# Nodes pass of a graph network kernel: another cyclic order of the steps on all four engines

## What was changed

The steps of the nodes pass stay on their engines and keep their code. Their order within a period and the number of periods by which each lies behind change, on all four engines. Listed in the order of a period, with the number of periods behind in brackets:

- POOL before: gather of both tiles (0), power of the last norm (6), scale and shift 1 (0), scale and shift 2 (2), power of squares 3 (3). After: power of squares 3 (5), gather of tile 0 (0), scale and shift 1 (1), gather of tile 1 (0), scale and shift 2 (3), power of the last norm (6).
- ACT after: copy_turned 2 (3), relu 1 (0), copy_hidden (1), squares_of_pre (5), relu 2 (2), squares_of_product (3), copy_silu (4), silu (6), copy_turned 1 (0).
- PE after: multiply 2 (3), turn 3 (4), head (1), turn 2 (2), turn 1 (0), multiply 3 (4), hidden (0).
- DVE after: measure and aggregate 2 (3), add_out (8), add_last (6), gain (7), add_gathered 1 (1), add_skip (2), add_gathered 2 (3), add_beta (7), measure and aggregate 1 (0), second_state (2), scale_product (4). Before, add_skip (0) came last in the period, and add_last was 5 and add_out 7 periods behind.

DVE's loop over the groups starts one group later (two are written out ahead of it), and one more DVE period follows the last.

```diff
@@ -991,24 +991,24 @@
 
                 if type(i) is int and i == 0 and q == 0:
                     pool.wait_ge(sums_copied.sem, sums_copied.all("edges4"))
+                p = pair(i, q, 5)
+                if p is not None:
+                    power_of_squares(p, summed3, sum3, eps_added3, var3, rstd_ready3, rstd3)
                 p = pair(i, q, 0)
                 if p is not None:
                     gather_tile(p, 0)
+                p = pair(i, q, 1)
+                if p is not None:
+                    scale_and_shift(1, p)
                 p = pair(i, q, 0)
                 if p is not None:
                     gather_tile(p, 1)
+                p = pair(i, q, 3)
+                if p is not None:
+                    scale_and_shift(2, p)
                 p = pair(i, q, 6)
                 if p is not None:
                     power_of_squares(p, summed_l, sum_l, eps_added_l, var_eps_l, rstd_ready_l, rstd_l)
-                p = pair(i, q, 0)
-                if p is not None:
-                    scale_and_shift(1, p)
-                p = pair(i, q, 2)
-                if p is not None:
-                    scale_and_shift(2, p)
-                p = pair(i, q, 3)
-                if p is not None:
-                    power_of_squares(p, summed3, sum3, eps_added3, var3, rstd_ready3, rstd3)
 
             for q in range(NPAIR):
                 pool_period(0, q)
@@ -1307,33 +1307,33 @@
 
             def act_period(i, q):
 
-                p = pair(i, q, 1)
-                if p is not None:
-                    copy_turned(1, p)
                 p = pair(i, q, 3)
                 if p is not None:
-                    squares_of_product(p)
+                    copy_turned(2, p)
                 p = pair(i, q, 0)
                 if p is not None:
                     relu_of_norm(1, p)
                 p = pair(i, q, 1)
                 if p is not None:
                     copy_hidden(p)
-                p = pair(i, q, 2)
-                if p is not None:
-                    relu_of_norm(2, p)
-                p = pair(i, q, 6)
-                if p is not None:
-                    silu(p)
                 p = pair(i, q, 5)
                 if p is not None:
                     squares_of_pre(p)
                 p = pair(i, q, 2)
                 if p is not None:
-                    copy_turned(2, p)
+                    relu_of_norm(2, p)
                 p = pair(i, q, 3)
                 if p is not None:
+                    squares_of_product(p)
+                p = pair(i, q, 4)
+                if p is not None:
                     copy_silu(p)
+                p = pair(i, q, 6)
+                if p is not None:
+                    silu(p)
+                p = pair(i, q, 0)
+                if p is not None:
+                    copy_turned(1, p)
 
             for ph, period in zip(EDGE_PASSES, (edges1_period, edges2_period, edges3_period, edges4_period)):
                 if ph == "edges2":
@@ -1731,12 +1731,9 @@
                 p = pair(i, q, 3)
                 if p is not None:
                     multiply_pair(2, p, W_av0, scaled, 1)
-                p = pair(i, q, 1)
-                if p is not None:
-                    multiply_to_hidden(p)
                 p = pair(i, q, 4)
                 if p is not None:
-                    multiply_pair(3, p, W_av1, pre_ready, 2)
+                    turn(3, p)
                 p = pair(i, q, 1)
                 if p is not None:
                     multiply_by_head(p)
@@ -1746,9 +1743,12 @@
                 p = pair(i, q, 0)
                 if p is not None:
                     turn(1, p)
-                p = pair(i, q, 3)
-                if p is not None:
-                    turn(3, p)
+                p = pair(i, q, 4)
+                if p is not None:
+                    multiply_pair(3, p, W_av1, pre_ready, 2)
+                p = pair(i, q, 0)
+                if p is not None:
+                    multiply_to_hidden(p)
 
             for q in range(NPAIR):
                 pe_period(0, q)
@@ -2444,56 +2444,54 @@
                     copy_half(1, i)
                 if q == NPAIR - 1 and (type(i) is not int or i < NGROUPS - 1):
                     copy_half(0, i + 1)
+                p = pair(i, q, 3)
+                if p is not None:
+                    measure_state(2, p)
+                    aggregate_state(2, p)
+                p = pair(i, q, 8)
+                if p is not None:
+                    add_out(p)
+                p = pair(i, q, 6)
+                if p is not None:
+                    add_last(p)
+                p = pair(i, q, 7)
+                if p is not None:
+                    gain(p)
                 p = pair(i, q, 1)
                 if p is not None:
                     add_gathered(1, p)
-                p = pair(i, q, 7)
-                if p is not None:
-                    add_beta(p)
+                p = pair(i, q, 2)
+                if p is not None:
+                    add_skip(p)
                 p = pair(i, q, 3)
                 if p is not None:
                     add_gathered(2, p)
                 p = pair(i, q, 7)
                 if p is not None:
-                    add_out(p)
-                p = pair(i, q, 4)
-                if p is not None:
-                    scale_product(p)
-                p = pair(i, q, 2)
-                if p is not None:
-                    second_state(p)
+                    add_beta(p)
                 p = pair(i, q, 0)
                 if p is not None:
                     measure_state(1, p)
-                p = pair(i, q, 0)
-                if p is not None:
                     aggregate_state(1, p)
                 p = pair(i, q, 2)
                 if p is not None:
-                    measure_state(2, p)
-                p = pair(i, q, 2)
-                if p is not None:
-                    aggregate_state(2, p)
-                p = pair(i, q, 6)
-                if p is not None:
-                    gain(p)
-                p = pair(i, q, 5)
-                if p is not None:
-                    add_last(p)
-                p = pair(i, q, 0)
-                if p is not None:
-                    add_skip(p)
+                    second_state(p)
+                p = pair(i, q, 4)
+                if p is not None:
+                    scale_product(p)
 
             dve.wait_ge(sums_copied.sem, sums_copied.all("edges4"))
             copy_half(0, 0)
-            for q in range(NPAIR):
-                dve_period(0, q)
-            with dve.Fori(1, NGROUPS - 1) as i:
+            for i in (0, 1):
+                for q in range(NPAIR):
+                    dve_period(i, q)
+            with dve.Fori(2, NGROUPS - 1) as i:
                 for q in range(NPAIR):
                     dve_period(i, q)
             for i in (NGROUPS - 1, NGROUPS):
                 for q in range(NPAIR):
                     dve_period(i, q)
+            dve_period(NGROUPS + 1, 0)
 
 
 # ---- launch: one core; inputs and outputs as the reference has them ----
```

More of the change, by code:

```diff
@@ L2457, in dve_period @@
                 if p is not None:
-                    add_out(p)
+                    add_beta(p)
+                p = pair(i, q, 0)
+                if p is not None:
+                    measure_state(1, p)
+                    aggregate_state(1, p)
+                p = pair(i, q, 2)
+                if p is not None:
+                    second_state(p)
                 p = pair(i, q, 4)
@@ L2461, in dve_period @@
                     scale_product(p)
-                p = pair(i, q, 2)
-                if p is not None:
-                    second_state(p)
-                p = pair(i, q, 0)
-                if p is not None:
-                    measure_state(1, p)
-                p = pair(i, q, 0)
-                if p is not None:
-                    aggregate_state(1, p)
-                p = pair(i, q, 2)
-                if p is not None:
-                    measure_state(2, p)
-                p = pair(i, q, 2)
-                if p is not None:
-                    aggregate_state(2, p)
-                p = pair(i, q, 6)
-                if p is not None:
-                    gain(p)
-                p = pair(i, q, 5)
-                if p is not None:
-                    add_last(p)
-                p = pair(i, q, 0)
-                if p is not None:
-                    add_skip(p)
             dve.wait_ge(sums_copied.sem, sums_copied.all("edges4"))
             copy_half(0, 0)
-            for q in range(NPAIR):
-                dve_period(0, q)
-            with dve.Fori(1, NGROUPS - 1) as i:
+            for i in (0, 1):
+                for q in range(NPAIR):
+                    dve_period(i, q)
+            with dve.Fori(2, NGROUPS - 1) as i:
                 for q in range(NPAIR):
```

## The program it belongs to

```python
h = relu(layernorm(x));  x = x + h @ W_sparse(edge_weight, src, dst)      # layer 0
h = relu(layernorm(x));  x = x + (relu(gcn(h) @ W1 + b1)) @ W2 + b2       # layer 1
h = relu(layernorm(x));  x = x + leaky(segment_sum(w * h[col]) @ W + b)   # layer 2
h = relu(layernorm(x));  x = x + _gnn_layer(_gnn_layer(h, 0), 1)          # layer 3

def _gnn_layer(x, row, col, W, b, g, beta):
    agg = segment_sum(x[col], row) / max(deg, 1)
    h = (x + agg) @ W.T + b
    return silu(layernorm(h) * g + beta)
```

## Baseline

| what | value |
|---|---|
| median of 3 runs | 3948.72 us |
| profiled execution, its time / its span | 3950.71 us / 3948.9 us |
| busy over the span: PE, DVE, POOL, ACT | 88%, 73%, 64%, 62% |
| stretch 2500 to 3000 us (nodes pass): PE, DVE, POOL, ACT busy | 478.10, 400.58, 372.07, 361.67 us |
| same stretch: granted TensorE clock, DMA share, GB/s | 0.98, 0.48, 164 |
| a gather in the nodes pass, issue to landing, lowest / median / highest | 4.0 / 5.3 / 8.9 us |
| load of half a group's rows, issue to landing, median | 6.4 us |

### One profiled run, no edit

One profiled execution on the slowest core, in us unless ns is written; L12 is line 12 of the kernel. 1 busy time (PEld: TensorE's weight loads), 2 busy tenths in 40 slices (PEclk: granted clock), 3 DMA queues, 4 the chain that ended last, 5 costly groups with the idle time before them and its releaser, 6 DMA issues.

```text
span 3948.9 us, 74665 instructions
## 1 busy us (share of the span) xinstructions
PE 3482.7 (88%) x18571; PEld 2800.9 (71%) x18571; DVE 2870.9 (73%) x8719; ACT 2464.7 (62%) x5983; POOL 2542.4 (64%) x4055
## 2 busy tenths in 40 slices
PE   7995899996689976679969999999999999999998
PEld 6774677774478863358857777777878777777876
DVE  8998676765656656645548777877878787878887
ACT  6774566663456644434447777777777776777776
POOL 3443777876744437645547777777777777777775
PEclk9997999996689985589989999999999999999999
DMA  8200666666645548844434444454444544444442
GB/s 336 95 0 22 197 207 206 209 198 189 225 149 184 191 158 238 243 124 138 127 136 156 170 157 165 160 175 150 160 175 146 172 153 165 163 173 154 166 166 101
DMA packets 246996, 651.66 MB, mean 165 GB/s; under 512 B 48511, under 2 KB 113847, under 8 KB 230552
## 3 DMA queue, kind: packets, MB, share of 16 engines
q1 hardware_dynamic: 161880, 392.03, 28.3%
q0 software_dynamic: 85056, 258.98, 22.0%
HBM read 403.94 MB, written 246.96 MB: 165 GB/s over the span
## 4 chain that ended last, share of the span: by engine, by line
DMA 21%; issue 20%; PE 19%; POOL 17%; DVE 16%; ACT 3%; DVEq 1%; POOLq 1%; SPq 0%; ACTq 0%
DMA got<-table,node_now 13%; DMA got<-table,idx_now 5%; PE bank L1555 4%; PE bank L1698 4%; POOL left L785 3%; POOL got L953 3%; POOL rstd L968 3%; PE bank L1368 2%; DVE left L2406 2%; DVE W_mask L1863 2%; POOL rec_sorted L795 2%; PE bank L1518 1%; PE bank L1531 1%; PE bank L1686 1%; POOL shift L976 1%
## 5 line engine op out<-in xcount | busy, mean ns | idle before, releaser
L1698 PE MATMUL bank<-W_av,turned 128*128 128x256 f32 x3136 | 819.8, 391 | 2.1 <-DVE pre L2417 1.6
L1698 PEld LDWEIGHTS bank<-W_av,turned 128*128 128x128 f32 x3136 | 560.5, 195 | 121.2 <-issue 12.5
L953 POOL DMA_INDIRECT got<-table,node_now x392 | 467.3, 1192 | 114.6 <-issue 112.1
L854 POOL DMA_INDIRECT got<-table,idx_now x294 | 325.5, 1107 | 158.6 <-issue 74.0
L1686 PE MATMUL bank<-ident,left 128*128 128x128 f32 x2352 | 319.1, 282 | 104.5 <-DVE left L2385 79.7
L1725 PE MATMUL bank<-W_head,hidden 128*128 128x256 f32 x1568 | 393.1, 380 | 4.4 <-ACT hidden L1267 4.4
L1469 PE MATMUL bank<-W_mask,rows 128*128 128x256 f32 x1568 | 380.3, 386 | 0.0
L1686 PEld LDWEIGHTS bank<-ident,left 128*128 128x128 f32 x2352 | 267.1, 144 | 158.6 <-DVE left L2385 80.0
L1712 PE MATMUL bank<-turned,W_gcn 128*128 128x256 f32 x1568 | 372.9, 381 | 1.4 <-ACT turned L1248 1.4
L1248 ACT ACTIVATE turned<-bank 128x512 f32<-128x512 f32 x392 | 232.7, 594 | 150.6 <-PE bank L1686 150.3
L1712 PEld LDWEIGHTS bank<-turned,W_gcn 128*128 128x128 f32 x1568 | 283.7, 191 | 55.7 <-ACT turned L1248 2.0
(11 more groups left out here) (259 smaller groups left out, 8765.0 us busy)
## 6 DMA issues: line engine op xcount, KB each, us to landing
got<-in_x SPq DMA_DIRECT2D x196, 256.0 KB, 2.9
table<-skip SPq DMA_DIRECT2D x7, 5376.0 KB, 38.3
out<-got SPq DMA_DIRECT2D x28, 1024.0 KB
table<-got SPq DMA_DIRECT2D x28, 1024.0 KB, 5.5
rows<-out SPq DMA_DIRECT2D x28, 1024.0 KB, 6.4
out<-pre SPq DMA_DIRECT2D x28, 1024.0 KB
out<-got SPq DMA_DIRECT2D x28, 768.0 KB
table<-got SPq DMA_DIRECT2D x28, 768.0 KB, 4.1
```

Source lines behind the costliest of these rows:

```text
L854: nc.gpsimd.indirect_dma_start(rows[:, g, :] if ph == "edges1" else got_e[:, g, :], None, out if ph == "edges1" else cells, bass.IndirectO ...
L953: nc.gpsimd.indirect_dma_start(got[:, g, :], None, table, bass.IndirectOffsetOnAxis(ap=node_now[:, g, N_LAST:N_LAST + 1].bitcast(I32), axi ...
L1698: last = pe.matmul(o, turned[:, 2 * place + t, c * P:(c + 1) * P], weight[:, c, :], start=(c == 0), stop=(c == 1 and bias is None))
```

## A guess before measuring

TensorE was taken to bound the nodes pass, though not at its own pace. The sum: 3949 - 137 (gap) + 9 (fill and drain) + 28 (store) + 20 (small waits) = 3869 us, range 3828 to 3945 us.

## Timing with the edit

The edit cost 5.1% of the run time.

The changed kernel takes 4149.0 us (median of 4 runs, 4147.72 to 4150.91) against 3949.93 us for the kernel before on the same chip: 1.0506 times the time, 95% interval 1.0488 to 1.0524. It is 199 us slower.

What follows compares the result with a forecast made beforehand.

Steps and rivals of the forecast that it cites:

- TensorE could run at 8.97 us a period, and 137 us are to be had: Nodes pass: periods take 9.67 us, undisturbed TensorE 8.97; the gap, some 137 us in all, is the most a new order returns.
- The wait for the gather nearly vanishes: Each gather starts over a period before its first reader, `add_gathered` 1, so a landing even 5 us late is hidden.
- Much of the gap comes once a group: Load and store start together, the gather lands late, `add_skip` waits 4.16 us and TensorE idles 2.02 us behind it.
- VectorE needs about 8.2 us a period and the other two less: New orders followed by the profile's durations: VectorE about 8.2 us, two other engines less, so 8.97 us feasible, with thin slack.
- new small waits: Allowance for waits the new order adds in each period of the nodes pass: 0.1 us a period, 20 us.
- The store costs 1 us a group after slack: `add_skip` of pair 3 releases the store only some 6 us before `add_last` of pair 0 needs it ended: 28 us allowed.
- the strongest way to the other side: Store ends 11 us after the load's issue, `add_last` stalls VectorE 5 us a group: about 4000 us; chance of slower 0.13.
- One more period of fill and drain costs 9 us: Nodes pass: the change gives back one more period of fill and drain, adding 9 us.

## Looking back

### Why the prediction was wrong

The prediction was 3869 us, faster; measured were 4149 us, slower by 199. The main cause of the measured outcome: the new order laid small POOL operations under VectorE additions that read two operands from SBUF. POOL is held until such an addition ends, so that operations of 0.2 us take 0.6, and these stand in a loop of POOL and ScalarE that now takes 10.24 us and sets the ordinary period, where TensorE needs 8.97 us. A second cause is the store that `add_last` waits for once a group. Queuing that store ahead of the load brought the changed kernel from 4149 to 4079.25 us; letting five additions read one operand from an idle PSUM bank besides, which leaves that operand out of the sums but keeps every wait, size and place in the order, brought it to 3865.22 us. The holds under these additions thus cost 214 us with the store out of the way.

Point by point:

- TensorE could run at 8.97 us a period, and 137 us are to be had. This held as a bound: with both causes out of the way a period of the pass takes 9.17 us in its steady part, and the kernel is 284 us faster than as changed and 90 us faster than the kernel before beside it (3955.54 us).
- The wait for the gather nearly vanishes. This held: `add_skip` no longer waits for it (249.9 us before), and its new first reader waits 10.8 us, once.
- Much of the gap comes once a group, when load and store start together and a gather lands late. That it comes at few places of a group, with gathers that land late, is borne out by the trace of the kernel before: of the seven periods of a group, one for each pair of tiles, those that end with `add_skip` of pair 4 and of pair 6, where the gather was awaited longest, took 12.04 and 11.65 us on average, the others 8.26 to 9.31. With the short period after each, these two places hold 4.4 of the 4.9 us that a group took beyond 7 x 8.97. That the joint start of load and store makes it is not borne out: with the store moved ahead of the load in the kernel before, the time fell by 31 us only, and the total wait for the gather stayed (249.7 us), with 81.5 us of it now behind the store alone. And part of the 137 us was POOL being held already: the PSUM operand took 45 us off the kernel before, and its wait for the gather fell to 170.0 us.
- VectorE needs about 8.2 us a period and the other two less, so 8.97 us stays feasible. This is the step that failed. It added up each engine by the durations that the old order had shown, and did not close the loop POOL, ScalarE, POOL. Those durations belong to the old alignment: `var` of power of squares 3 had a median of 195 ns there and 653 ns after the change, with the same operands. By the lengths without collision the loop would be 10.24 - (0.46 + 0.37 + 0.45) = 8.96 us, an estimate from the chain of waits for `var`, one `var_eps` and one `shift`. It had no slack against 8.97 us, so every hold in it lengthens the period. The run with both edits showed 9.17 us, with one `var_eps` still held for 0.21 us by an instruction with two SBUF operands that had not been changed. What was missing was over 1 us a period, where the sum allowed 0.1 us of new small waits.
- The store costs 1 us a group after slack. This was mis-sized: `add_last` waits 4.9 us for it on average. Queuing the store first saves 70 us as the kernel stands (2.5 us a group) and 146 us when the additions do not collide (5.2 us a group). The stall had been named as the strongest way to the other side, with 5 us a group, and it came: the store ended 12.4 us after the load's issue, where 11 had been reckoned. But the 70 us gained by its removal are the smaller part of the loss.
- One more period of fill and drain costs 9 us. This was not seen: the span outside the 195 periods from the first `add_skip` to the last was 2062.6 us before and 2060.2 us after.

The Trainium skill states the mechanism on the page SBUF — State Buffer, section "Who interferes with whom": a VectorE instruction with two SBUF inputs contends with a GpSimd instruction that reads SBUF. This trace agrees: 0.65 us against 0.19 for the same operation, under the same addition, once that takes one operand from PSUM.

What stays open: the PSUM operand frees all of POOL's operations under five additions at once, so how much each of the held operations costs alone was not tried. Whether the loop or TensorE would set the period with no hold at all was not run either; 8.96 and 8.97 us are too close to tell. Moving `squares_of_product` ahead of relu 2, with the store queued first, broke the loop but made other collisions (3984.39 us), so it settles nothing about the loop by itself. And no run takes from the kernel before the late landing of its gathers alone.

### What to carry to other kernels

When steps are reordered, follow each loop that runs through several engines and back to its start, and compare its length with the period, and not only the sum of each engine: this one closed between POOL and ScalarE, which were busy for only 76% and 63% of the stretch from 2500 to 3000 us. Do not carry the length of a POOL operation from one order to another; look at which VectorE instruction it will lie under, and keep POOL steps that are waited for away from additions with two SBUF operands, or take one operand from PSUM where it can stand there (in these runs the bank held none of the kernel's data). Where a step is moved later, ask also which transfers it releases and who waits for them: here the room between a store's issue and the addition that needs it ended went from 18.8 us (2991.88 to 3010.66 in the kernel before) to 7.0 (3030.23 to 3037.22 after), and the store took 11.85.

### What the runs showed of the hardware

An addition of 128x512 f32 with two SBUF operands (0.69 us) holds a POOL operation of 128x2 that starts under it until it ends: 0.58 to 0.65 us against 0.18 to 0.21. A SCALAR_TENSOR_TENSOR of 128x256 with two SBUF tensors does so too (0.42 us against 0.21), and it and two such additions in a row held one for 1.64 us. The issue of an indirect gather, whose indices lie in SBUF, is held as well: 1.59 us against 1.09 in the run with `squares_of_product` first, and in the kernel before up to 1.61 us, where with the PSUM operand none took more than 1.11. The PSUM operand leaves the length of the addition as it is (medians of `add_skip` 679 to 691 ns against 680 to 693), so in these medians the hold shows in POOL's rows and not in those of VectorE.
